# Turning graph 0's adjacency tile by tile, an on-chip edge product, and GpSimd norm outputs in a four-layer graph network

## What was changed

- Graph 0's adjacency is turned by row tile of what is loaded: a step `transpose_a(m)` waits for loaded tile m alone and writes one block of each of the four PSUM banks. ScalarE's high parts then wait for all four steps.
- The edge factors are loaded as two columns (a pair) for each of the 16 rows and 7 relations; VectorE multiplies the edge weights by them, and the edge terms become two matmuls of 512 and 384 columns with a left side of ones.
- The fp32 outputs of norms 1 and 2 (`x1`, `x2`) are written by GpSimd in place of VectorE; the low parts, the skip sum and `y3` wait for them.
- The transposed x of graph 0 uses another PSUM bank, and warm-up matmuls are 10 + 2 at the start (they were 14, in steps of 4, 4, 2, 2, 2) and 2 late, as before.
- The lists of all five engines have new orders, the loads included. Ahead of the other loads stand the edges; `a_load 0` stands ahead of the relation weights, and `x_load 1` and `at_load 1` behind them. On ScalarE `w_rel_hi` stands behind `a_hi_first 3`; it stood behind `a_hi_first 1`.

```diff
-        edge_w_sb, edge_f_sb = (graph[k].hid[0:REL].rearrange("p k n -> p (k n)")[:, 0:NREL * C]
-                                .rearrange("p (r c) -> p r c", r=NREL) for k in range(2))
+        edge_w_sb, edge_sb = (graph[k].hid[0:REL].rearrange("p k n -> p (k n)")[:, 0:NREL * C]
+                              .rearrange("p (r c) -> p r c", r=NREL) for k in range(2))
+        edge_f_sb, edge_ones = sb("edge_f", [REL, NREL, 2]), sb("edge_ones", [REL, P])
...
-                sp.dma_start((edge_w_sb, edge_f_sb)[k], edges[k]).then_inc(s["edges_loaded"], 16)
+                sp.dma_start(*((edge_w_sb, edges[0]), (edge_f_sb[:], edges[1][:, :, 0:2]))[k]).then_inc(s["edges_loaded"], 16)
...
-                (at_load, 0, 0), (consts_load,), (edges_load, 0), (edges_load, 1), (x_load, 0), (at_load, 0, 1),
-                (at_load, 0, 2), (at_load, 0, 3), (x_load, 1), (w_rel_load,), (at_load, 1, 0), (at_load, 1, 1),
-                (w_gcn_load,), (rel_b_load,), (bias_rows_load,), (a_load, 0), (w_back_load, 0), (a_load, 1),
+                (edges_load, 0), (edges_load, 1), (at_load, 0, 0), (consts_load,), (x_load, 0), (at_load, 0, 1),
+                (at_load, 0, 2), (at_load, 0, 3), (a_load, 0), (bias_rows_load,), (w_rel_load,), (rel_b_load,),
+                (w_gcn_load,), (x_load, 1), (at_load, 1, 0), (a_load, 1), (at_load, 1, 1), (w_back_load, 0),
                 (w_back_load, 1), (w_back_load, 2), (store, 0, 0), (store, 0, 1), (store, 1, 0), (store, 1, 1)])
...
+            def normalize(b, k, dst, src, some):
+                for t in some:
+                    ins = p.tensor_scalar(dst[:, t], src[:, t], b.rstd[k][:, t:t + 1], b.shift[k][:, t:t + 1],
+                                          ALU.mult, ALU.add)
+                return ins
+
+            def x1(g):
+                b = graph[g]
+                pool.wait_ge(s["x1_norm_done"], g + 1)
+                normalize(b, 0, b.x1, b.y1, range(T)).then_inc(s["x1_done"], 1)
+
+            def x2(g):
+                b = graph[g]
+                pool.wait_ge(s["x2_norm_done"], g + 1)
+                normalize(b, 1, b.x2, b.y2, range(T)).then_inc(s["x2_done"], 1)
...
-                (constants,), (idents,), (vectors,), (x_scaled_last,), (x_lo_last,), (gcn_fold,), (x_and_bias, 0),
-                (w_gcn_lo,), (weights_lo, 3), (weights_lo, 4), (x_and_bias, 1), (norm_power, 0, 0),
-                (norm_power, 1, 0), (sums_of_taps, 0), (gin_diagonal,), (weights_lo, 5), (sums_of_taps, 1),
-                (hidden_lo_first, 0), (hidden_lo_first, 1), (weights_lo, 6), (h1_sum, 0), (h1_lo, 0), (features, 0),
-                (h1_sum_lo, 0), (features, 1), (kernel_lo, 0, 0), (x3T_and_shift, 0), (h1_lo, 1), (h1_sum, 1),
-                (kernel_lo, 0, 1), (h1_sum_lo, 1), (x3T_and_shift, 1), (kernel_lo, 0, 2), (kernel_lo, 0, 3),
-                (kernel_lo, 1, 0), (kernel_lo, 1, 1), (kernel_lo, 1, 2), (kernel_lo, 1, 3)])
+                (constants,), (idents,), (vectors,), (gcn_fold,), (x_scaled_last,), (x_and_bias, 0), (gin_diagonal,),
+                (x_lo_last,), (norm_power, 0, 0), (x1, 0), (w_gcn_lo,), (x_and_bias, 1), (norm_power, 1, 0), (x1, 1),
+                (weights_lo, 3), (x2, 0), (weights_lo, 4), (weights_lo, 5), (weights_lo, 6), (sums_of_taps, 0),
+                (sums_of_taps, 1), (hidden_lo_first, 0), (x2, 1), (hidden_lo_first, 1), (h1_lo, 0), (features, 0),
+                (h1_sum, 0), (x3T_and_shift, 0), (h1_sum_lo, 0), (features, 1), (h1_lo, 1), (kernel_lo, 0, 0),
+                (h1_sum, 1), (kernel_lo, 0, 1), (h1_sum_lo, 1), (kernel_lo, 0, 2), (x3T_and_shift, 1),
...
-                act.wait_ge(s["a_psum"], t + 1)
+                act.wait_ge(s["a_psum"], T)
...
-                act.wait_ge(s["edge_psum"], NREL)
+                act.wait_ge(s["edge_psum"], 2)
...
-                (warm_table,), (at_hi, 0, 0), (x_hi, 0), (at_hi, 0, 1), (relation_rows,), (at_hi, 0, 2),
-                (at_hi, 0, 3), (a_hi_first, 0), (a_hi_first, 1), (w_rel_hi,), (a_hi_first, 2), (a_hi_first, 3),
-                (x_hi, 1), (at_hi, 1, 0), (at_hi, 1, 1), (atx_hi, 0), (ax_hi, 0), (sum_rows, 0), (a_hi_last, 0),
-                (w_back_hi, 0), (a_hi_last, 1), (bias_rows,), (w_back_hi, 1), (w_gcn_hi,), (w_back_hi, 2),
...
+                (warm_table,), (at_hi, 0, 0), (x_hi, 0), (relation_rows,), (at_hi, 0, 1), (at_hi, 0, 2),
+                (at_hi, 0, 3), (a_hi_first, 0), (a_hi_first, 1), (a_hi_first, 2), (a_hi_first, 3), (w_rel_hi,),
+                (ax_hi, 0), (bias_rows,), (sum_rows, 0), (atx_hi, 0), (a_hi_last, 0), (x_hi, 1), (at_hi, 1, 0),
+                (a_hi_last, 1), (at_hi, 1, 1), (bias_rows_hi,), (w_back_hi, 0), (atx_hi, 1), (sum_rows, 1),
+                (w_back_hi, 1), (ax_hi, 1), (w_back_hi, 2), (x1_hi, 0), (w_back_hi, 3), (w_gcn_hi,), (w_back_hi, 4),
+                (p1_hi, 0, 0), (p1_hi, 0, 1), (w_back_hi, 5), (g1_hi, 0, 0), (g1_hi, 0, 1), (g1, 0, 0), (g1, 0, 1),
+                (p2_hi, 0, 0), (p2_hi, 0, 1), (x1_hi, 1), (w_back_hi, 6), (relu2, 0, 0), (relu2, 0, 1),
+                (w_back_scaled, 3), (p1_hi, 1, 0), (p1_hi, 1, 1), (w_back_hi, 7), (g1_hi, 1, 0), (g1, 1, 0),
+                (g1_hi, 1, 1), (g1, 1, 1), (w_back_scaled, 4), (x2_hi, 0), (w_back_scaled, 5), (p2_hi, 1, 0),
+                (w_back_scaled, 6), (w_back_hi, 8), (p2_hi, 1, 1), (agg_hi, 0), (relu2, 1, 0), (relu2, 1, 1),
+                (hidden, 0, 0), (hidden_hi, 0, 0), (hidden, 0, 1), (hidden_hi, 0, 1), (x2_hi, 1), (tap_sums_hi, 0),
...
+            def edge_product():
+
+                v.memset(edge_ones[:], 1.0).then_inc(s["edge_scaled"], 1)
+                dve.wait_ge(s["edges_loaded"], 2 * 16)
+                v.tensor_tensor(edge_sb, edge_w_sb, edge_f_sb[:, :, 0:1].to_broadcast([REL, NREL, C]), ALU.mult)\
+                    .then_inc(s["edge_scaled"], 1)
...
-                v.tensor_copy(graph[g].xT_whole, graph[g].bank[2 + g].bitcast(F16)).then_inc(s["xT_done"], 1)
+                v.tensor_copy(graph[g].xT_whole, graph[1].bank[2 + g].bitcast(F16)).then_inc(s["xT_done"], 1)
...
-            def x1(g):
-                b = graph[g]
-                dve.wait_ge(s["x1_norm_done"], g + 1)
-                x1_at[g] = step(normalize(b, 0, b.x1, b.y1, range(T)))
-
             def x1_lo(g):
                 b = graph[g]
                 dve.wait_ge(s["x1_hi_done"], T * (g + 1))
-                dve.wait_ge(dve_step, x1_at[g])
+                dve.wait_ge(s["x1_done"], g + 1)
                 v.tensor_tensor(b.x1_pair[1], b.x1, b.x1_pair[0], ALU.subtract).then_inc(s["x1_lo_done"], 1)
 
 
...
             def skip_sum(g):
                 b = graph[g]
+                dve.wait_ge(s["x1_done"], g + 1)
...
-            def x2(g):
-                b = graph[g]
-                dve.wait_ge(s["x2_norm_done"], g + 1)
-                normalize(b, 1, b.x2, b.y2, range(T)).then_inc(s["x2_done"], 1)
...
             def y3(g):
                 b = graph[g]
+                dve.wait_ge(s["x2_done"], g + 1)
...
-                (zero_products,), (x_lo_first,), (at_lo, 0, 0), (at_lo, 0, 1), (zero_biases,), (xT_copy, 0),
-                (at_lo, 0, 2), (at_lo, 0, 3), (a_lo_first, 0), (relation_rows_hi,), (a_lo_first, 1),
-                (relation_ranks,), (sum_cols, 0), (a_lo_first, 2), (a_lo_first, 3), (w_rel_lo,), (at_lo, 1, 0),
-                (at_lo, 1, 1), (xT_copy, 1), (atx_lo, 0), (ax_lo, 0), (a_lo_last, 0), (relation_max, 0, 0),
-                (a_lo_last, 1), (relation_max, 0, 1), (shift_rows,), (relation_max, 0, 2), (ax_lo, 1), (sum_cols, 1),
-                (bias_ranks,), (relation_sum_first, 0), (atx_lo, 1), (relation_max, 0, 3), (relation_sum_last, 0),
...
+                (zero_products,), (edge_product,), (at_lo, 0, 0), (zero_biases,), (x_lo_first,), (relation_rows_hi,),
+                (at_lo, 0, 1), (xT_copy, 0), (at_lo, 0, 2), (at_lo, 0, 3), (a_lo_first, 0), (a_lo_first, 1),
+                (a_lo_first, 2), (a_lo_first, 3), (sum_cols, 0), (relation_ranks,), (w_rel_lo,), (atx_lo, 0),
+                (ax_lo, 0), (shift_rows,), (relation_max, 0, 0), (a_lo_last, 0), (relation_max, 0, 1),
+                (relation_max, 0, 2), (at_lo, 1, 0), (a_lo_last, 1), (relation_max, 0, 3), (sum_cols, 1),
+                (at_lo, 1, 1), (xT_copy, 1), (relation_sum_first, 0), (atx_lo, 1), (ax_lo, 1),
+                (relation_sum_last, 0), (norm_variance, 0, 0), (relation_max, 1, 0), (relation_max, 1, 1),
+                (x1_lo, 0), (relation_max, 1, 2), (bias_ranks,), (p1_lo, 0), (relation_max, 1, 3),
+                (relation_sum_last, 1), (relation_sum_first, 1), (g1_lo, 0), (norm_variance, 1, 0), (skip_sum, 0),
+                (p2_lo, 0), (x1_lo, 1), (y2_sum, 0, 0), (y2_sum, 0, 1), (y2_stats, 0, 1), (y2_stats, 0, 0),
+                (norm_variance, 0, 1), (p1_lo, 1), (norm_root, 0, 1, 0), (norm_root, 0, 1, 1), (norm_root, 0, 1, 2),
+                (norm_root, 0, 1, 3), (w_back_lo, 0), (norm_root, 0, 1, 4), (norm_root, 0, 1, 5),
```

(122 more changed lines are left out.)

65 lines of the change are left out of this document (3 added, 62 removed).

## What the kernel has to compute

```python
x = _layernorm(x + _L0_gnn_ref(x, adj, adj, W, W_edges, b))   # 7 relations: adj twice, shift, their transposes, identity; max over them
x = _layernorm(x + _L1_gnn_ref(x, adj, ...))                  # two graph convolutions with batch norm, and a skip
x = _layernorm(x + _L2_gnn_ref(x, adj, eps, W1, b1, W2, b2))  # GIN: ((1+eps) x + adj x) through a two-layer MLP
x = _layernorm(x + _L3_gnn_ref(x, adj, ...))                  # conv1d 1 and 17 taps, Gaussian kernel messages, GRU

# layer 0
HW  = einsum('bnf,rfo->rbno', features, W[:, :F]) + einsum('rd,rdo->ro', W_edges, W[:, F:])[:, None, None, :]
out = max_r(einsum('rbnm,rbmo->rbno', A, HW)) + b
```

## Where the time went without the edit

| | us |
|---|---|
| measured, median of 3 (lowest, highest) | 130.86 (130.46, 132.17) |
| the profiled execution's own time | 131.3 |
| span of its slowest core | 129.5 |
| spans of the 8 cores | 126.4 to 129.5 |
| TensorE matmul busy | 110.0 (85%) |
| VectorE busy | 94.1 (73%) |
| ScalarE busy | 77.4 (60%) |
| GpSimd busy | 52.8 (41%) |

### Profiler output for the unedited kernel

The page is one execution under the profiler, slowest core; times in us unless marked ns, Lnnn a source line. Parts: engine busy times, 40 slices in busy tenths (PEclk is TensorE's granted clock), DMA queues, the critical chain, the costliest instruction groups (busy, mean ns, idle before and its releaser), DMA issues.

```text
span 129.5 us, 2335 instructions; the slowest of 8 cores (126.4 to 129.5 us)
## 1 busy us (share of the span) xinstructions
PE 110.0 (85%) x780; PEld 68.0 (53%) x780; DVE 94.1 (73%) x269; ACT 77.4 (60%) x175; POOL 52.8 (41%) x105
## 2 busy tenths in 40 slices
PE   6955959999999989999759679999999999999500
PEld 2333824476666444635426247867688754468200
DVE  0007948999998957799779948752896884598990
ACT  4208659885955168436574497479899245554370
POOL 8680033007594042940030044868899963000000
PEclk9997699999999999999999999999999999999965
DMA  4899999810000000000000000000000000000014
GB/s 107 127 279 304 269 322 348 286 75 16 3 5 3 3 0 0 0 0 5 0 0 0 0 0 8 0 0 0 5 0 0 0 0 5 0 0 0 0 45 119
DMA packets 4895, 7.55 MB, mean 58 GB/s; under 512 B 370, under 2 KB 2674, under 8 KB 4756
## 3 DMA queue, kind: packets, MB, share of 16 engines
q1 hardware_dynamic: 4884, 7.41, 19.7%
HBM read 6.89 MB, written 0.52 MB: 57 GB/s over the span
## 4 chain that ended last, share of the span: by engine, by line
PE 39%; DVE 13%; issue 12%; ACT 12%; DMA 9%; POOL 9%; SPq 3%; POOLq 0%; DVEq 0%
PE psum L1352 12%; DMA w_raw<-in_weights_dram 9%; PE psum L1347 6%; PE psum L1348 6%; PE psum L1342 2%; PE psum L1343 2%; ACT w_hi L614 2%; DVE stats L1003 2%; DVE row L1050 2%; POOL rstd L508 2%; ACT two L753 2%; DVE at_lo L1156 1%; PE psum L1338 1%; PE psum L1337 1%; PE psum L1336 1%
## 5 line engine op out<-in xcount | busy, mean ns | idle before, releaser
L1347 PE MATMUL psum<-h_hi,w_hi 128*128 128x256 f16 (+1 forms) x52 | 11.7, 274 | 0.0
L1348 PE MATMUL psum<-h_hi,w_lo 128*128 128x256 f16 (+1 forms) x52 | 11.7, 272 | 0.0
L416 POOL TENSOR_TENSOR a_lo<-a_in,a_hi 128x512 f16<-128x512 f32 x8 | 10.0, 1268 | 2.2 <-ACT a_hi L614 2.2
L416 POOL TENSOR_TENSOR pair_lo<-two,pair_hi 128x512 f16<-128x512 f32 x2 | 2.3, 1152 | 18.6 <-ACT pair_hi L753 10.3
L708 ACT ACTIVATE pair_hi<-row,shift,rstd 128x128 f16<-128x128 f32 x16 | 6.6, 486 | 5.0 <-POOL shift L510 3.7
L1342 PE MATMUL psum<-at_hi,pair_hi 128*128 128x512 f16 x24 | 9.1, 380 | 0.5 <-ACT pair_hi L722 0.5
L1352 PE MATMUL psum<-at_hi,pair_lo 128*128 128x512 f16 x32 | 9.2, 379 | 0.0
L614 ACT ACTIVATE w_hi<-w_raw 128x384 f16<-128x384 f32 (+6 forms) x11 | 6.4, 610 | 4.6 <-DMA w_raw<-in_weights_dram 2.5
L1343 PE MATMUL psum<-at_lo,pair_hi 128*128 128x512 f16 x24 | 9.1, 379 | 0.0
L1067 DVE TENSOR_REDUCE row<-psum 128x128 f32<-128x896 f32 x8 | 8.6, 1080 | 0.0
L614 ACT ACTIVATE pair<-psum 128x256 f16<-128x256 f32 (+1 forms) x10 | 3.8, 416 | 6.2 <-PE psum L1352 6.2
(11 more groups left out here) (259 smaller groups left out, 359.6 us busy)
## 6 DMA issues: line engine op xcount, KB each, us to landing
w_raw<-in_weights_dram SPq DMA_DIRECT2D x1, 1088.0 KB, 15.0
at_in<-in_adjT_dram SPq DMA_DIRECT2D x4, 256.0 KB, 7.8
at_in<-in_adjT_dram SPq DMA_DIRECT2D x2, 512.0 KB, 13.0
a_in<-in_adj_dram SPq DMA_DIRECT2D x2, 512.0 KB, 11.3
w_raw<-in_weights_dram SPq DMA_DIRECT2D x1, 642.0 KB, 14.2
row<-in_x_dram SPq DMA_DIRECT2D x2, 256.0 KB, 9.2
out_dram<-row SPq DMA_DIRECT2D x4, 128.0 KB, 1.9
w_raw<-in_weights_dram SPq DMA_DIRECT2D x1, 448.0 KB, 12.3
```

The costliest lines, as they stand in the source:

```text
L416: return nc.gpsimd.tensor_tensor(dst, src, hi, ALU.subtract)
L1347: nc.tensor.matmul(dst, weights[0], hi, start=start, stop=False)
L1348: nc.tensor.matmul(dst, weights[1], hi, start=False, stop=False)
```

## A guess before measuring

TensorE was taken to set the end from 20 us on, so closing its gaps pays: 0.8 + 1.6 + 0.3 + 0.6 = 3.3 us, 130.9 - 3.3 = 127.6 us, range 124.6 to 131.0 us.

## Measured

The edit cost 1.8% of the run time.

The changed kernel took 132.81 us (median of 4, 132.63 to 134.45) against 130.70 us for the kernel before beside it: the ratio is 1.018 with a 95% interval of 1.013 to 1.023. It is 2.1 us slower; 127.6 us was forecast. The profiled execution took 132.91 us, its slowest core 131.1 us (130.7, 129.8, 130.6, 131.1, 130.9, 129.9, 130.4 and 130.7 for cores 0 to 7, where the kernel before had 126.4 to 129.5).

What follows compares the result with a forecast made beforehand.

Steps and rivals of the forecast that it cites:

- TensorE busy nearly without a gap from 20 us on: From 20 us to the last stage TensorE sets the end, except some 4 us between 60 and 80 us.
- the middle and the end: Stages after the start, orders only permuted: 0.6 us gain, as the 60 to 70 us stretch has 2.15 us idle.
- turning each row tile as it lands: TensorE's gap from 8.6 to 11.4 us: some transposes move in, adjacency product starts before x transposes; 0.8 us gain.
- the wait of TensorE on ScalarE's last two tiles of the turned adjacency: From 17.5 to 20 us: weight conversion now stands behind all four adjacency tiles, so the 1.6 us wait goes.
- the clock: Granted clock of 0.63 behind the first gap costs 1.7 us; the gap shortens but stays, so 0.3 us back.
- GpSimd's fp32 outputs: Norms: VectorE loses 5.5 us of work; GpSimd needs at most 4 x 1.27 us per output; no separate gain counted.
- The rival: GpSimd's outputs come late for both graphs' low parts and skip sum, losing the gain plus 1 us a graph: 132.8 us.

## Looking back

### Why the prediction was wrong

**The main cause of the loss, which the prediction did not have.** The forecast had TensorE busy nearly without a gap from 20 us on, and took the middle and the end, "where the orders are only permuted", as a gain of 0.6 us. That step failed. In GpSimd's list the permutation moved the low part of graph 1's x from ahead of the graph convolution's weight scaling to behind it, behind graph 0's x plus bias and behind the GIN's diagonal. The weight scaling waits until TensorE has done the shift products, at 20.8 us. So the low part ended at 30.05 us in place of 21.5 us, while TensorE, ahead of its former self, needed it at 27.7. TensorE waited 2.5 us, and behind the wait its granted clock fell to half (512 columns in 0.63 us, not 0.38, to about 34 us). With that one step moved ahead of x plus bias and the diagonal, still behind the weight scaling, and nothing else changed, the kernel took 130.25 us, 0.6% less than the kernel before, where the changed kernel took 1.8% more: the placement cost 2.4%, 3.1 us, and is more than the whole loss.

**The wait and the clock share the cost.** With 11 matmuls on zeros put into the gap the granted clock stayed at 1.00 from 28 to 34 us in all 8 cores (0.72 in the changed kernel's slowest) and the kernel took 0.8 us less (1.012 times the kernel before in place of 1.018), which is barely clear of noise. In the traces the wait is 2.5 us, and the same matmuls behind it take 4.7 us at the fallen clock and 3.0 us at the full one: 1.7 us for the clock. "TensorE: Matmul & The Clock Gate" in the Trainium skill (Part 1) says that a hardware block switches the array between 1.2 and 2.4 GHz by how busy it has been; these rows agree: the clock fell after the idle 2.5 us from 27.7 to 30.2 and not where that time was filled. It did so in 7 of the 8 cores; in core 5 it stayed at 1.00 behind the same wait.

**Where the time went.** Graph 1's first relation product has the same work of TensorE in front of it in both kernels. In the slowest core it starts at 35.45 us in the kernel before and at 37.85 in the changed one. By the columns of its matmul records TensorE was 2.6 us ahead at 20 us; then come the wait of 2.5 us, 1.7 us for the clock, and 0.84 us in front of the product itself, where it waits for ScalarE's high part of a product that TensorE has just ended: 2.4 us late. From there to the end of the span the changed kernel is faster, 93.3 us against 94.1.

**The start: one term held, the others came and went.** The forecast gave 0.8 us to turning each row tile as it lands, 1.6 us to the wait of TensorE on ScalarE's last two tiles of the turned adjacency, and 0.3 us to the clock, 2.7 us in all. The 1.6 us wait is gone: from 17.5 to 20 us TensorE is busy 2.50 us in every core of all six profiles of kernels with the new start (0.91 in the slowest core before). The other two terms are not steady. From 8.6 to 11.4 us the slowest core's TensorE, busy 0.25 us before, is busy 2.28 us in the changed kernel and 0.75 with the low part moved, where it waited 2.4 us for the high part of x and the clock was 0.50 from 12 to 16 us. So the lead at 20 us was 1.1 to 2.6 us in the six profiles. The forecast also read the gaps as the kernel's, and they were those of its slowest cores: from 17.5 to 20 us TensorE was busy 2.48 us or more in five of the eight cores of the kernel before.

**The norm outputs: mis-sized the other way.** The forecast allowed GpSimd's fp32 outputs no term of their own ("only part of it can show"), and its strongest way to the slower side was that they come late. They are worth 1.8 us: with both outputs of both graphs back on VectorE, in the changed kernel's orders, the kernel took 135.44 us, 1.4% more than the changed kernel (1.032 and 1.018 times the kernel before, each measured beside it). From graph 1's first relation product to the end it took 95.0 us, against 93.3 for the changed kernel and 94.1 for the kernel before; so with the outputs on VectorE, each right in front of the low part that reads it, the new orders lose 0.9 us there, where the forecast had a gain of 0.6 for the orders alone. GpSimd's pieces take longer, as this row of the page after shows (342 ns on VectorE before), but they run beside VectorE, which is busy 92.3 us with them on GpSimd and 97.0 with them back:

```profile
L502 POOL TENSOR_SCALAR row<-row,rstd,shift 128x128 f32<-128x128 f32 x16 | 7.5, 478 | 4.0 <-DVE shift L1067 3.7
```

The rival's mechanism, a low part late in GpSimd's queue, was the right one, but for the x of layer 0 and not for the norms. Its 132.8 us is the measured time by luck.

**A lead at 20 us did not arrive at the end.** The sum of the forecast took 2.7 us won at the start as 2.7 us at the end. With the low part of x in time, the lead by the columns of the matmul records in the slowest core was 1.3 us at 20 and at 28 us and 0.3 us at graph 1's first relation product, and the kernel took 0.7 us less than the kernel before. 0.84 us of it goes at 34.3 us, in a wait that the kernel before does not have: ScalarE turns the product that TensorE has just ended into its high part from 34.4 to 35.0 us, and graph 1's first relation product starts at 35.2. Two attempts to take waits away did not help. With the GIN's weight piece converted earlier, a wait of 1.5 us between 60 and 80 us went, two others of 1.4 us together came, and the time was the same within its interval (0.992 against 0.994 of the kernel before). With a relation tile as filler in front of the 0.84 us, TensorE waited 1.1 us for VectorE at an earlier place, and the ratio was 0.999. TensorE's idle time from 60 to 80 us is 4.15 us in the kernel before, 4.18 in the changed one, 4.16 and 3.97 in the two with the low part in time. That points to VectorE, ScalarE and GpSimd as what sets the pace there, and not TensorE; which single step of them is the last to bind was not settled.

### What to carry to other kernels

In hand-ordered queues a permutation is a change: for each step that moved, find what the steps now ahead of it wait for, and compare its new end with when its reader comes, which a gain elsewhere has made earlier. An engine that becomes faster at the start meets the first late producer, and an idle wait of TensorE can be paid twice, by the wait (2.5 us here) and by the half clock behind it (1.7 us, in 7 of 8 cores). A lead won in one stage counts at the end only as far as the stages behind it are held by the same engine. And a gap of the slowest core is not yet a gap of the kernel: see first how much of it the other cores have.
